# Router logits for four token tiles at a time, with the padded router weights stationary

### What is the reference?

```python
def _L0_ffn_ref(x, Wg, W1, W2, W3, Ws1, Ws2, Ws3):
    E = 8
    K = 2
    xf = x.reshape(-1, c)                       # 2048 tokens x 256
    router = xf @ Wg                            # 2048 x 8 logits
    top_logits, idx = jax.lax.top_k(router, K)
    probs = jax.nn.softmax(top_logits.astype(jnp.float32), axis=-1).astype(x.dtype)
    w = jnp.zeros((n, E), x.dtype).at[jnp.arange(n)[:, None], idx].add(probs)
    h = jax.nn.silu(jnp.einsum('tc,ech->eth', xf, W1)) * jnp.einsum('tc,ech->eth', xf, W2)
    y = jnp.einsum('eth,ehc,te->tc', h, W3, w)
    hs = jax.nn.silu(xf @ Ws1) * (xf @ Ws2)     # the shared expert
    y = y + (hs @ Ws3).reshape(b, t, c)
```

### What was edited?

The router runs once for four tiles. wg is padded with zeros from 8 to 32 columns and is the stationary operand; the four tiles' x2T (128 columns each) move, and tile i's result goes to the 32 PSUM partitions from 32 i on, so that each tile uses a column group of its own. ScalarE moves the 128x128 result to lgT, TensorE transposes it back in the next iteration, and ScalarE moves the first 8 of each 32 columns to lg_all. So each group makes two increments of lg_mm and of lg_ok. After the last tile, the up products of the shared expert's chunk 4 come between the router and its transpose. The waits of x2_transpose are rewritten for the new order.

```diff
--- before.py
+++ after.py
@@ -30,6 +30,7 @@
 HP = H // 2
 VW = DH + 1
 E = 8
+EP = 32
 R = N // P
 HE = 352
 KH = 3
@@ -43,7 +44,7 @@
 HALF = GN // 2
 UN = G * (FULL + 1)
 LEAD = 4
-ARENA = 22000
+ARENA = 22200
 RING = 8
 TOP = 2
 NS = (TOP * T + E * (P - 1)) // P
@@ -181,7 +182,8 @@
     qc = sb("qc", [P, HP, P])
     small = sb("small", [P, 10])
     bo = sb("bo", [P, D])
-    wg = sb("wg", [P, KD, E])
+    wg = sb("wg", [P, KD, EP])
+    lgT = sb("lgT", [P, P])
     ident, mask = keep["ident"], keep["mask"]
     mask64, mask_sw = sb("mask64", [P, HB]), sb("mask_sw", [P, P])
     h2_all, x2_all, x2T_all, lg_all = keep["h2"], keep["x2"], keep["x2T"], keep["lg"]
@@ -226,7 +228,7 @@
 
 
     pBo, pV, pTok, pQ, pK, pX2T = ps[:, 512:768], ps[:, 3072:3328], ps[:, 0:256], ps[:, 3584:3840], ps[:, 3072:3328], ps[:, 0:256]
-    pY, pOT, pX1T, pLg = ps[:, 2048:2304], ps[:, 1536:1792], ps[:, 512:768], ps[:, 0:8]
+    pY, pOT, pX1T, pLg = ps[:, 2048:2304], ps[:, 1536:1792], ps[:, 512:768], ps[:, 0:P]
 
     pO = Z.rearrange("p (b c) -> p b c", b=2)[:, :, 0:HP * VW].rearrange("p b (h d) -> p b h d", d=VW)
 
@@ -370,9 +372,9 @@
 
         def x2_transpose(t):
             ge(pe, s["x2_ok"], t + 1)
-            ge(pe, s["lg_ok"], t)
-            if t == 0:
-                ge(pe, s["h0_ok"], 4)
+            ge(pe, s["x2T_ok"], t)
+            ge(pe, s["lg_ok"], max(2 * (t // GT) - 1, 2 * ((t - 1) // GT)))
+            ge(pe, s["h0_ok"], min(t + 4, NT))
             for c in range(KD):
                 last = tr(pX2T[:, c * P:(c + 1) * P], x2_all[:, t, c * P:(c + 1) * P], ident[:])
             last.then_inc(s["x2_tr"], 1)
@@ -420,12 +422,19 @@
                           ident[:])
             last.then_inc(s["o_tr"], 1)
 
-        def router(t):
-            ge(pe, s["x2T_ok"], t + 1)
-            ge(pe, s["h0_ok"], min(t + 5, NT))
+        def router(g):
+            ge(pe, s["x2T_ok"], GT * (g + 1))
+            ge(pe, s["h0_ok"], min(GT * g + 8, NT))
             for c in range(KD):
-                last = mm(pLg, x2T_all[:, t, c, :], wg[:, c, :], start=c == 0, stop=c == KD - 1)
+                for i in range(GT):
+                    last = mm(pLg[EP * i:EP * (i + 1), :], wg[:, c, :], x2T_all[:, GT * g + i, c, :],
+                              start=c == 0, stop=c == KD - 1)
             last.then_inc(s["lg_mm"], 1)
+
+        def logit_transpose(g):
+            ge(pe, s["lg_ok"], 2 * g + 1)
+            ge(pe, s["h0_ok"], min(GT * g + 9, NT))
+            tr(pLg, lgT[:], ident[:]).then_inc(s["lg_mm"], 1)
 
         def tok(t):
             ge(pe, s["x2T_ok"], t - 3)
@@ -542,8 +551,12 @@
                 cw_transpose(k + 1)
             if k == -1:
                 project_v(0)
-            if within(k - 2):
-                router(k - 2)
+            if within(k - 2) and (k - 2) % GT == GT - 1:
+                router((k - 2) // GT)
+            if k == NT + 2:
+                sh.up(pe, 4)
+            if within(k - 6) and (k - 6) % GT == 0:
+                logit_transpose((k - 6) // GT)
             if k == NT - 1:
                 sh.gate(pe, 1)
             if k == NT:
@@ -629,9 +642,14 @@
                 last = nc.scalar.activation(oT[:, 1, HB * a:HB * a + HB], pOT[:, P:2 * P][:, swapped(a)], ACT.Copy)
             last.then_inc(s["oT_ok"], 1)
 
-        def move_logits(t):
-            ge(act, s["lg_mm"], t + 1)
-            nc.scalar.activation(lg_all[:, t, :], pLg, ACT.Copy).then_inc(s["lg_ok"], 1)
+        def move_lgT(g):
+            ge(act, s["lg_mm"], 2 * g + 1)
+            nc.scalar.activation(lgT[:], pLg, ACT.Copy).then_inc(s["lg_ok"], 1)
+
+        def move_logits(g):
+            ge(act, s["lg_mm"], 2 * g + 2)
+            nc.scalar.activation(lg_all[:, GT * g:GT * (g + 1), :], pLg.rearrange("p (i e) -> p i e", i=GT)[:, :, 0:E], ACT.Copy)\
+                .then_inc(s["lg_ok"], 1)
 
         def exp_cw(t):
             ge(act, s["cwd_ok"], t + 1)
@@ -678,8 +696,13 @@
                 inverse_norms(k)
             if within(k + 1):
                 move_x1T(k + 1)
-            if within(k - 3):
-                move_logits(k - 3)
+            if within(k - 3) and (k - 3) % GT == GT - 1:
+                move_lgT((k - 3) // GT)
+            if within(k - 7) and (k - 7) % GT == 0:
+                move_logits((k - 7) // GT)
+            if k == NT + 2:
+                sh.silu(act, 4)
+                move_logits(G - 1)
             if k == NT:
                 sh.silu(act, 1)
             if k == NT + 1:
@@ -952,7 +975,7 @@
     hb = keep["hb"][0:S * N].rearrange("(s t n) d -> t n s d", s=S, t=NT)
 
     def weights(sp):
-        sp.wait_ge(att["lg_ok"], NT)
+        sp.wait_ge(att["lg_ok"], 2 * G)
         sp.dma_start(keep["w12"], io["w12"]).then_inc(keep["w_in"], 16)
         sp.dma_start(keep["w3"], io["w3"]).then_inc(keep["w_in"], 16)
 
@@ -1004,7 +1027,7 @@
 
         if g == 0 and half == 0:
             pe.wait_ge(att["h2_ok"], NT)
-            pe.wait_ge(att["lg_ok"], NT)
+            pe.wait_ge(att["lg_ok"], 2 * G)
         ge(pe, u["h_ok"], (g + 1) * (FULL + 1))
         ge(pe, u["y_ok"], GT * g + half)
         pY = pYs[half]
@@ -1019,7 +1042,6 @@
         last.then_inc(u["y_mm"], 1)
 
     def tensor(pe):
-        up(pe, LEAD)
         for n in range(LEAD + 1, UN):
             g, j = chunk(n)
             gate(pe, n)
@@ -1036,7 +1058,7 @@
         nc.scalar.activation(sil[:, n % 2, cols], gate, ACT.Silu).then_inc(u["sil_ok"], 1)
 
     def scalar(act):
-        for n in range(LEAD, UN):
+        for n in range(LEAD + 1, UN):
             silu(act, n)
             if n == LEAD + 3:
                 act.wait_ge(r_ok, DIFF)
@@ -1081,7 +1103,7 @@
             link(v.tensor_tensor(onehot[:], bc(rev, [P, E, NT]), each_e(fi[:, :]), ALU.is_equal))
 
         dve.wait_ge(r_in, 48)
-        dve.wait_ge(att["lg_ok"], NT)
+        dve.wait_ge(att["lg_ok"], 2 * G)
         link(v.tensor_copy(b["lga"][:], lg_all[:, :, :].rearrange("p t e -> p e t")))
         first_of(b["lga"][:, :, :], m1, b["gsel"], b["rank"], f1, b["oneh1"])
         product(dve, LEAD + 0)
@@ -1824,7 +1846,7 @@
         "l1b": a["L1_ffn_bias"].reshape(KD, P).T,
         "x": xp, "wtok": rows(wt), "gamma": a["L0_tok_gamma"], "small": small, "qc": qc.transpose(1, 0, 2),
         "wq": rows(a["L0_attn_Wq"].T), "wk": rows(a["L0_attn_Wk"].T), "wv": rows(a["L0_attn_Wv"].T),
-        "wo": rows(a["L0_attn_Wo"].T), "bo": a["L0_attn_bo"], "wg": rows(a["L0_ffn_Wg"]),
+        "wo": rows(a["L0_attn_Wo"].T), "bo": a["L0_attn_bo"], "wg": rows(np.pad(a["L0_ffn_Wg"], ((0, 0), (0, EP - E)))),
         "ident": np.eye(P, dtype=x.dtype), "mask": mask, "mask64": mask64, "rowid": rowid, "blank": blank.reshape(NS, 2 * P),
     }
     return {k: np.ascontiguousarray(v) for k, v in out.items()}
```

### Where does the old version spend its time?

One profiled execution on the slowest core, in us unless ns is written; L12 is line 12 of the kernel. 1 busy time (PEld: TensorE's weight loads), 2 busy tenths in 40 slices (PEclk: granted clock), 3 DMA queues, 4 the chain that ended last, 5 costly groups with the idle time before them and its releaser, 6 DMA issues. The chain is left out here.

```text
span 671.5 us, 16519 instructions
## 1 busy us (share of the span) xinstructions
PE 625.9 (93%) x6301; PEld 453.3 (68%) x6302; DVE 340.3 (51%) x708; ACT 268.7 (40%) x597; POOL 219.1 (33%) x272
## 2 busy tenths in 40 slices
PE   5898999999999999998999999999999999848996
PEld 3676777777777777655555556777777777626885
DVE  3376788888888888636211121222222222238964
ACT  1464555555555555531211110333223333204874
POOL 1022222222222222210777761122222222238931
PEclk9799999999999999999999999999999999966999
DMA  6116400000000000007932022111121112263002
GB/s 223 59 62 214 131 14 15 14 15 14 15 14 14 15 2 3 2 2 298 380 128 87 1 48 37 62 62 63 58 67 62 59 59 94 71 190 124 17 34 78
DMA packets 32449, 48.77 MB, mean 73 GB/s; under 512 B 5329, under 2 KB 28433, under 8 KB 32001
## 3 DMA queue, kind: packets, MB, share of 16 engines
q1 hardware_dynamic: 27136, 37.63, 16.9%
q0 software_dynamic: 4528, 9.39, 4.2%
q10 hardware_dynamic: 720, 0.86, 0.4%
HBM read 29.21 MB, written 18.68 MB: 71 GB/s over the span
## 5 line engine op out<-in xcount | busy, mean ns | idle before, releaser
L1231 POOL DMA_INDIRECT ys<-arena_all,row_of x39 | 37.4, 960 | 142.7 <-DVE arena_all L1304 141.0
L703 POOL TENSOR_TENSOR arena_all<-arena_all 128x1024 f32<-128x1024 f32 x16 | 37.8, 2361 | 107.4 <-ACT arena_all L622 107.4
L981 PE MATMUL ps<-x2T,ws_all 128*128 128x512 f32 x160 | 72.7, 600 | 0.0
L162 DVE TENSOR_TENSOR arena_all<-arena_all,ps 128x352 f32<-128x352 f32 x39 | 20.3, 522 | 87.8 <-PE ps L122 87.8
L697 POOL TENSOR_TENSOR arena_all<-arena_all 128x1 f32<-128x1 f32 x48 | 26.3, 548 | 104.5 <-DVE arena_all L758 104.5
L139 PE MATMUL ps<-arena_all 128*128 (+1 forms) x234 | 57.1, 380 | 0.7 <-ACT arena_all L153 0.7
L1051 DVE TENSOR_TENSOR sh_hT<-sh_sil,ps 128x512 f32<-128x512 f32 (+1 forms) x24 | 15.5, 644 | 77.8 <-PE ps L981 71.1
L114 PE MATMUL ps<-arena_all 128*128 x156 | 53.6, 466 | 0.6 <-ACT arena_all L1289 0.6
L146 ACT ACTIVATE arena_all<-ps 128x352 f32<-128x352 f32 x39 | 18.1, 463 | 86.7 <-PE ps L114 86.7
L122 PE MATMUL ps<-arena_all 128*128 x156 | 52.6, 460 | 0.0
L981 PEld LDWEIGHTS ps<-x2T,ws_all 128*128 128x128 f32 x160 | 29.1, 190 | 33.0 <-issue 32.9
(11 more groups left out here) (193 smaller groups left out, 1261.2 us busy)
## 6 DMA issues: line engine op xcount, KB each, us to landing
arena_all<-in_w SPq DMA_DIRECT2D x1, 5632.0 KB, 16.7
xs<-zeros_all SPq DMA_DIRECT2D x1, 4992.0 KB, 18.0
arena_all<-xs SPq DMA_DIRECT2D x39, 128.0 KB, 2.0
x2T<-ys SPq DMA_DIRECT2D x16, 256.0 KB, 3.5
arena_all<-in_x SPq DMA_DIRECT2D x16, 192.0 KB, 2.4
arena_all<-in_w SPq DMA_DIRECT2D x1, 3072.0 KB, 25.2
hb<-h_all SPq DMA_DIRECT2D x16, 128.0 KB, 3.3
x<-hb SPq DMA_DIRECT2D x8, 256.0 KB, 4.1
```

What stands on the lines that cost most here:

```text
L703: nc.gpsimd.tensor_tensor(w[:, :, :].rearrange("p j c -> p (j c)"), ex[:], rn[:], ALU.mult)\
L981: last = nc.tensor.matmul(out, ws12[:, c, cols], x2T_all[:, GT * g:GT * (g + 1), c, :], start=c == 0, stop=c == KD - 1)
L1231: nc.gpsimd.indirect_dma_start(out=keep["ys"], out_offset=bass.IndirectOffsetOnAxis(ap=row_of[:, k:k + 1], axis=0), in_=yo[:, k % 2, :], i ...
```

### How long did it take before?

| what | value |
|---|---|
| median of 3 runs | 673.55 us (672.72 to 674.32) |
| profiled execution | 673.27 us, its span 671.5 us, granted clock 0.976 |
| PE busy | 625.9 us (93%) |
| PEld busy | 453.3 us (68%) |
| DVE, ACT, POOL busy | 340.3, 268.7, 219.1 us |
| stretch 160.0 to 176.4 us, one tile | PE busy 16.31 of 16.40 us, DVE 13.35, ACT 9.61, POOL 4.65 |
| router matmuls, L427 | x64, median 256 ns; their weight loads 192 ns |
| ScalarE's moves of logits, L634 | x16, median 168 ns |

### What was expected?

The prediction took TensorE to bound the attention loop and VectorE's top-2 chain to release the slot counts. About 0.3 us from the loop and 1.5 us from the tail made +1.8 us: 675.3 us, range 673.2 to 678.2 us.

### Faster or slower?

Run time went up by 0.8%.

The changed kernel takes 679.88 us, median of 5 runs (677.19 to 680.08), against 673.55 us (672.72 to 674.32): a ratio of 1.008, 95% interval 1.0054 to 1.0106. Timed once more against another 8 runs of the kernel before, it took 678.02 us (676.96 to 678.68) against 674.41 us, a ratio of 1.0053 (1.0034 to 1.0071). The prediction was 675.3 us with a range up to 678.2: right in its direction, less than a third of the difference first measured.

The account below looks back on a forecast made before the run.

Parts of the forecast that it names:

- the last logits come late: Tail after the last tile: logits at 307.7 instead of 306.2, so VectorE's top-2 chain and everything behind start about 1.5 us later.
- The attention loop: Loop over tiles: 0.5 us gained in some 11 router-free tiles, 0.8 us given back in three with 16 passes; about 0.3 us longer.
- The rival that 11 tiles save 0.44 us each: Attention loop: L489 follows TensorE's queue, not ScalarE's move; 4.8 us less against 2.3 more, 671.0 us; chance of over 0.2% faster 0.09.
- The one in which the column groups do not overlap: New router's products: 16 passes take 1.7 us instead of about 0.7, kernel nearer 680 us; no chance of its own given.
- +1.8 us, all of it on the path: Whole kernel: the later start of the chain and everything behind it, with the loop, adds 1.8 us, giving 675.3 us.

Follow-up runs that it names:

- the changed kernel again: The changed kernel, unchanged, timed and traced a second time against the kernel before: 678.02 us against 674.41, a ratio of 1.0053.
- late logits alone: Kernel before, old router kept, with the up products of chunk 4 moved ahead of the last tile's router: 674.87 us against 673.29, a ratio of 1.003.
- late logits with the longer stream: Kernel before with chunk 4's up products ahead of the last router and 24 idle TensorE waits at the start: 679.24 us against 674.41, a ratio of 1.0069.

### Why was the prediction right in direction and too small?

The changed kernel is slower mainly through two costs: the last logits reach their user 1.4 us later, and twelve more TensorE instructions ahead of an unchanged loop make that loop 2.0 us longer. Only the first was in the prediction's sum. In the first measurement a third came on top in the traced execution, 2.9 us of low clock. Two marks are used below. The transposes of w, the attention weights of a tile, run on TensorE once a tile, and the last of them ends the attention loop. The slot counts are the first TensorE work that needs all logits.

**Forecast and found: the last logits come late.** The prediction said that the last group's transpose, behind a whole chunk of up products of the shared expert, delays VectorE's choice of the experts by 1.5 us, and that this chain and not TensorE releases the slot counts. The counts came 25.33 us behind the last transpose of w instead of 23.97: +1.4 us, with TensorE's idle before them grown from 1.86 to 3.69 us. Putting the same up products ahead of the last router in the kernel before, with nothing else changed, cost 1.6 us (674.87 against 673.29). Putting the transpose ahead of them in the changed kernel brought the counts back to 24.06 us and left the kernel at 675.56 us, and moving the counts one chunk later removed the idle and left it at 674.75 us, both against 673.29.

**The attention loop: right.** The prediction said that removing the router from a tile frees almost nothing, because the products behind it already start within 0.08 us of their operand, and that every fourth tile pays 0.27 us for its 16 passes. Measured: a tile without the router takes 16.41 us instead of 16.44, with a new wait of 0.25 us on ScalarE's move of the transposed w, and one with it about 16.67 us, 0.23 more than before. From its third tile on the loop is about 0.4 us longer where 0.3 was forecast. The rival that 11 tiles save 0.44 us each fell by that wait. The one in which the column groups do not overlap, with 1.7 us for 16 passes, fell by the 0.58 us in which they start. The Trainium skill, page "TensorEngine Tiling (Array Packing)", section "When to Use Tiling", gives a stationary operand of 32 columns four-fold column tiling; by that rule four such matmuls share the array, and the trace agrees: four passes start within 0.02 us and the next four 0.09 us behind them, so 0.11 us for four, where one pass of 128 columns over the whole array takes 0.11 us from start to start (L473).

**The step that failed: "+1.8 us, all of it on the path", as if everything behind the counts only shifted.** The attention loop and the late logits did come to 1.8 us (0.4 + 1.4). But everything behind the counts was put at nothing without a reason. The loop over expert tiles, whose source is unchanged, took 129.31 us for 15 turns instead of 127.29, so 2.0 us more. The traces of the changed kernel record 12 TensorE instructions more than before, all ahead of that loop: the four transposes, each a weight load and a matmul, and four more waits. With 24 idle waits added at the start of the kernel before, which come to 12 instructions in its trace, and nothing else, the loop took 129.31 us as well, and its idle at the first weight load of a turn went from 0.19 to 0.32 us. With only the order of work changed, and the number of instructions as before, it stayed at 127.29. The cost is thus shown to come from the longer instruction stream ahead of the loop. What in the machine makes that place slower is open. The Trainium skill, page "Advanced Engine Details and Errata", section "ISA Cache", says that instructions are cached in lines of 16 KB, 256 instructions. A loop that lies differently across such lines would be one explanation, and no run here shows it.

**The sum with both:** 0.4 + 1.4 + 2.0 = 3.8 us over the kernel before. The second measurement was 3.6 us over it (678.02 against 674.41), and the two lower runs of the first 3.6 and 3.8 us (677.19 and 677.35 against 673.55). The kernel before with both costs put in and the old router kept, the order of work and the 24 idle waits, took 4.8 us more (679.24 against 674.41), as much as the two singly (1.6 and 3.3 us). About 1 us of that goes with the waits and not with the change: with them the opening was longer too.

**A term that was missing: the clock.** In the first traced execution the granted clock fell to the lower of its two levels, 1.2 GHz, within the 3.69 us of idle: it was 1.00 from 312 to 313 us and 0.50 from 313.5 to 320 us, and TensorE had been idle since 310.8. The way from the counts to the expert loop was 2.9 us longer than before. A second trace of the same program had the same idle, a clock of 1.00 in that stretch and 0.1 us more than before. So the fall is a risk behind this wait and not a fixed price. Of four traces with 3.7 us of idle one has the fall; the three with 1.9 to 2.0 us of idle, the kernel before among them, kept the full clock. That is too few to show that the longer idle raises the risk. Whether the clock also made the other two runs near 680 us is open: only one of the three was traced, and the mean granted clock of the others is 0.982 and 0.980, not below the 0.976 of the runs near 677.

The range was 673.2 to 678.2 us. It allowed neither for a second cost as large as the first nor for the clock.

### What carries over to other kernels?

Work that is batched for one engine makes its last consumer wait for the batch and for every hop behind it, so look first at where the last result is used: here 0.03 us a tile was to be won and 1.4 us to be lost. Work that fills the wait behind such a result was worth as much here as getting the result sooner (674.75 and 675.56 us). When a kernel has a loop in its instruction stream, compare the time of a turn in the two traces before explaining a difference by the change itself, for the instructions ahead of the loop can change it: here twelve of them cost 2.0 us in 15 turns.

### What did the runs show of the hardware?

- Twelve more instructions ahead of a TensorE loop made each of its turns 0.13 us longer (idle at the first weight load 0.19 to between 0.31 and 0.33 us; 15 turns 127.29 to 129.31 us), the same for waits as for the transposes and waits of the change.
- The same idle of 3.7 us was followed by a granted clock of about half in one trace and of 1.00 in three others: the changed kernel again, late logits alone, and late logits with the longer stream.
- Four float32 passes with 32 stationary columns each, on four column groups, started within 0.02 us, and four such passes took 0.11 us, as much as one pass of 128 columns over the whole array.
- Single executions differ in their opening: the third transpose of w starts between 75.7 and 79.1 us in the eight traces, and the two latest are those of the kernels with 24 waits (12 instructions) added at the start, in which the full clock is first on record at 30.3 and 30.7 us instead of 17 to 20. The end differs by 1 us or so. So a trace is best compared stretch by stretch from a mark.
